# Last mixture of a conv-attention hybrid: tokens on partitions, gates as per-partition scalars

### What does this kernel compute?

```python
def _L3_ffn_ref(x, Ins_tk, gate_w, expert_w, expert_b, gamma_w, beta_w, rmod_w):
    xf = x.reshape(-1, L)                                   # 8192 tokens x 128
    ins = Ins_tk[0]
    logits = xf @ gate_w + jnp.mean(ins @ rmod_w, axis=0)   # 8 experts
    probs = jax.nn.softmax(logits.astype(jnp.float32), axis=-1)
    rw, sel = jax.lax.top_k(probs, TOP_K)                   # TOP_K = 2
    combine = jnp.sum(jax.nn.one_hot(sel, E, dtype=rw.dtype) * rw[..., None], axis=1)
    gam = jnp.mean(ins @ gamma_w.T, axis=0)
    bet = jnp.einsum('nh,ehd->ed', ins, beta_w) / N_I
    eo = jnp.einsum('nl,eld->end', xf, expert_w) + expert_b[:, None, :]
    mod = gam[:, None, None] * eo + bet[:, None, :]
    out = jnp.einsum('ne,end->nd', combine, mod)
```

### What does the change do?

The expert product turns round. Before, the expert's weights were the stationary side and 512 gated tokens ran through, once for each expert. Now a block of 128 tokens is the stationary side and four experts' weights (512 columns) run through; a chunk is eight such units. VectorE multiplies each expert's 128 columns by that token's gate, a scalar of the partition, and adds them up in 32 steps, each waiting for the one before; in the tail two banks take turns. TensorE turns the sum back through an identity, on top of the bias product, in eight products of 128 columns. The factor gam goes into the weights once. The gates are no longer stored, spread through memory or spread by a product with ones. Between first mixture and third round, the loads of the update's operands are issued ahead of the store of the last tokens, and value loads have their own semaphore, waited for at the first weighing of a group.

```diff
-FE_STEPS = {**{e: (f"mul{e}",) for e in range(E)}, **{e + 1: (f"mix{e}", f"mul{e + 1}") for e in range(E - 1)}, E: (f"mix{E - 1}",), E + 1: ("bias",),
-            E + 2: ("out",)}
+FE_STEPS = {**{2 * u: f"unit{u}" for u in range(2 * CT)}, 4 * CT + 1: "turn", 4 * CT + 2: "out"}
...
-                c = 2 * (b - 2)
-                put_fe(here, 1, c)
-                for e in range(E):
-                    here.setdefault(12 + e, []).append(("fl", c + 1, f"load{e}"))
-                put_fe(here, 35, c + 1)
+                for h in range(2):
+                    put_fe(here, 1 + 32 * h, 2 * (b - 2) + h)
             for h in range(2):
                 put(here, 18 + 21 * h, "ff", 2 * (b - 1) + h, FF_STEPS)
-            for e in range(E):
-                here.setdefault(46 + e, []).append(("fl", 2 * (b - 1), f"load{e}"))
...
-        bc3 = weights[:, 0:4096].rearrange("p (e t) -> p e t", t=CH)
+        mixed = [weights[:, v * CH:(v + 1) * CH].rearrange("p (k d) -> p k d", k=CT) for v in range(2)]
+        gates3 = weights[:, 1024:1024 + NCH * CT * E].rearrange("p (c k e) -> p c k e", c=NCH, k=CT)
...
+        def unit_bank(c, u):
+            return scores[1][:, 0:CH] if c >= NCH - 4 and u % 2 else s1[:]
...
+        GROUP_LOADS = {"plain": 12, "hash": 14, "update": 12}
...
-                sp.dma_start(v_op[g].rearrange("p k h e -> p (k h e)"), src[(b * GROUPS + g) * 128:(b * GROUPS + g + 1) * 128, :]).then_inc(loaded[g], 16)
+                sp.dma_start(v_op[g].rearrange("p k h e -> p (k h e)"), src[(b * GROUPS + g) * 128:(b * GROUPS + g + 1) * 128, :]).then_inc(values_in[g], 16)
...
-            keep_tokens(B - 1)
             for g in range(GROUPS):
                 load_group(2, 0, g)
+            keep_tokens(B - 1)
...
-                elif stage == "ff" and step == "store":
-                    if c != ON_CHIP:
-                        pool.wait_ge(f_set, c + 1)
-                        pool.dma_start(weight_dram[:, c * CH:(c + 1) * CH], f_lane(c).scaled).then_inc(weight_out, 16)
-                elif stage == "fl":
-                    e = int(step[4:])
-                    pool.wait_ge(weight_out, 16 * (loads_before(c) + 1))
-                    if c:
-                        pool.wait_ge(f_mix, (loads_before(c) - 1) * E + e + 1)
-                    pool.dma_start(bc3[:, e, :], weight_dram[e:e + 1, c * CH:(c + 1) * CH].partition_broadcast(128)).then_inc(bc3_in, 16)
...
-                    if step.startswith("mul") and c == ON_CHIP:
-                        e = int(step[3:])
-                        for ahead in (0, 1) if e == 0 else (e + 1,):
-                            if ahead == 0:
-                                pe.wait_ge(f_set, c + 1)
-                                pe.wait_ge(one_hots_set, 1)
-                            elif ahead > 1:
-                                pe.wait_ge(f_mix, c * E + ahead - 1)
-                            if ahead < E:
-                                mm(gate_bank[ahead % 2], one_hots[:, ahead, :], first_lane.scaled).then_inc(gate_ps, 1)
-                    elif step.startswith("mix"):
-                        e = int(step[3:])
-                        if e == 0 and c:
+                    if step.startswith("unit"):
+                        u = int(step[4:])
+                        k, half = u // 2, u % 2
+                        apart = c >= NCH - 4
+                        if u == 0 and c:
                             pe.wait_ge(f_out, c)
-                        pe.wait_ge(f_mix, c * E + e + 1)
-                        mm(s1[:], w3[:, e, :], mixed[e % 2][:], start=(e == 0), stop=False).then_inc(f_used, 1)
-                    elif step == "bias":
-                        mm(s1[:], bias3, gate_t[c % 2], start=False, stop=True).then_inc(f_ps, 1)
+                        if u > apart:
+                            pe.wait_ge(f_acc, c * 2 * CT + u - apart)
+                        mm(unit_bank(c, u), att[:, c * CH + k * 128:c * CH + (k + 1) * 128],
+                           w3[:, half * 4:(half + 1) * 4, :].rearrange("p e d -> p (e d)")).then_inc(f_y, 1)
+                    elif step == "turn":
+                        pe.wait_ge(f_acc, (c + 1) * 2 * CT)
+                        for k in range(CT):
+                            here = s1[:, k * 128:(k + 1) * 128]
+                            mm(here, bias3, gate_t[c % 2][:, k * 128:(k + 1) * 128], start=True, stop=False)
+                            ins = mm(here, mixed[c % 2][:, k, :], mat("ident"), start=False, stop=True)
+                        ins.then_inc(f_ps, 1)
...
+                if (qq, kt) == (0, 0):
+                    pe.wait_ge(values_in[g], 16 * (r * B + b + 1))
...
+                        link(dve.tensor_copy(gam_row, s0[:, 72:72 + E]))
+                        for e in range(E):
+                            dve.tensor_scalar(w3[:, e, :], w3[:, e, :], gam_row[:, e:e + 1], None, ALU.mult)
...
-                        dve.tensor_scalar(gate_t[c % 2], bank[0:E, :], 1.0, None, ALU.mult)
-                        if 0 < c < NCH - 1:
-                            dve.wait_ge(weight_out, 16 * c)
-                        dve.tensor_scalar(lane.scaled, bank[0:E, :], gam, None, ALU.mult).then_inc(f_set, 1)
+                        dve.tensor_copy(gates3[:, c, :, :], little[:, 4, :, :])
+                        dve.tensor_scalar(gate_t[c % 2], bank[0:E, :], 1.0, None, ALU.mult).then_inc(f_set, 1)
...
-                    if step.startswith("mul"):
-                        e = int(step[3:])
-                        if c == ON_CHIP:
+                    if step.startswith("unit"):
+                        u = int(step[4:])
+                        k, half = u // 2, u % 2
+                        if u == 0 and c > 1:
+                            dve.wait_ge(f_ps, c - 1)
+                        dve.wait_ge(f_y, c * 2 * CT + u + 1)
+                        into, ps = mixed[c % 2][:, k, :], unit_bank(c, u)
+                        for i in range(4):
+                            e = half * 4 + i
+                            y, gate = ps[:, i * 128:(i + 1) * 128], gates3[:, c, k, e:e + 1]
                             if e == 0:
-                                for x in range(E):
-                                    ins = dve.tensor_scalar(one_hots[:, x, :], mats[0:E, M["ones"], :], mats[0:E, M["ident"], x:x + 1], None, ALU.mult)
-                                ins.then_inc(one_hots_set, 1)
-                            dve.wait_ge(gate_ps, e + 1)
-                        elif e == 0:
-                            dve.wait_ge(bc3_in, 16 * E * (loads_before(c) + 1))
-                        if c * E + e > 1:
-                            dve.wait_ge(f_used, c * E + e - 1)
-                        gates = gate_bank[e % 2] if c == ON_CHIP else bc3[:, e, :]
-                        dve.tensor_tensor(mixed[e % 2][:], part(att, c), gates, ALU.mult).then_inc(f_mix, 1)
+                                ins = dve.tensor_scalar(into, y, gate, None, ALU.mult)
+                            else:
+                                ins = dve.scalar_tensor_tensor(out=into, in0=y, scalar=gate, in1=into, op0=ALU.mult, op1=ALU.add)
+                            if i < 3:
+                                link(ins)
+                        ins.then_inc(f_acc, 1)
+                        dve.wait_ge(f_acc, c * 2 * CT + u + 1)
```

The tail's plan becomes:

```diff
+    for i, step in enumerate(FF_STEPS.values()):
         for h in range(2):
-            tail.setdefault(12 + i, []).append(("ff", NCH - 2 + h, step))
-    put_fe(tail, 13, NCH - 3)
-    put_fe(tail, 26, NCH - 2)
-    for e in range(E):
-        tail.setdefault(25, []).append(("fl", NCH - 1, f"load{e}"))
-    put_fe(tail, 38, NCH - 1)
+            tail.setdefault(20 + 2 * i, []).append(("ff", NCH - 2 + h, step))
+    for i, step in enumerate(FE_STEPS.values()):
+        tail.setdefault(22 + 2 * i, []).append(("fe", NCH - 3, step))
+    put_fe(tail, 50, NCH - 2)
+    put_fe(tail, 70, NCH - 1)
```

More of the change, by code:

```diff
@@ L135, in put_fe @@
     def put_fe(into, base, c):
-        for off, steps in FE_STEPS.items():
-            for step in steps:
-                into.setdefault(base + off, []).append(("fe", c, step))
+        for off, step in FE_STEPS.items():
+            into.setdefault(base + off, []).append(("fe", c, step))
     start = {}
@@ L224, in side_plan @@
     put_fe(tail, 0, NCH - 4)
-    for e in range(E):
-        tail.setdefault(e + 1, []).append(("fl", NCH - 3, f"load{e}"))
-    for i, (off, step) in enumerate(FF_STEPS.items()):
+    for i, step in enumerate(FF_STEPS.values()):
         for h in range(2):
-            tail.setdefault(12 + i, []).append(("ff", NCH - 2 + h, step))
-    put_fe(tail, 13, NCH - 3)
-    put_fe(tail, 26, NCH - 2)
-    for e in range(E):
-        tail.setdefault(25, []).append(("fl", NCH - 1, f"load{e}"))
-    put_fe(tail, 38, NCH - 1)
+            tail.setdefault(20 + 2 * i, []).append(("ff", NCH - 2 + h, step))
[3 more added lines that the diff above has]
+    put_fe(tail, 70, NCH - 1)
```

(27 more changed lines are left out.)

### Where does the old version spend its time?

How to read it: one execution, slowest core, us unless ns; L and a number is a source line. 1 busy time by engine, 2 the same in 40 slices (tenths; PEclk the granted TensorE clock), 3 DMA queues, 4 the chain that set the end, 5 groups by cost and what they waited for, 6 DMA issues and landing times. The chain is left out here.

```text
span 4566.7 us, 172950 instructions
## 1 busy us (share of the span) xinstructions
PE 4266.9 (93%) x78949; PEld 2396.8 (52%) x78950; DVE 1968.6 (43%) x4098; ACT 3229.5 (71%) x3613; POOL 490.8 (11%) x827
## 2 busy tenths in 40 slices
PE   5999999999989999997999999999999998888887
PEld 2555555555554444443555566666666664444442
DVE  4555443555446556653444543222222223333333
ACT  3787777777883333324888899999999996556650
POOL 1111111000000000000111111000000001111111
PEclk7999999999999999998999999999999999999997
DMA  5443333222223132323333343333333334344432
GB/s 131 120 120 105 104 90 111 79 70 70 77 68 56 50 76 62 73 63 68 98 103 111 116 117 107 97 100 95 97 98 96 96 98 95 91 91 98 99 86 50
DMA packets 183249, 414.97 MB, mean 91 GB/s; under 512 B 37664, under 2 KB 39730, under 8 KB 181932
## 3 DMA queue, kind: packets, MB, share of 16 engines
q1 hardware_dynamic: 132748, 255.94, 20.4%
q0 software_dynamic: 49760, 147.89, 13.2%
HBM read 283.11 MB, written 95.40 MB: 83 GB/s over the span
## 5 line engine op out<-in xcount | busy, mean ns | idle before, releaser
L1022 ACT ACTIVATE ring<-scores 128x1024 f32<-128x1024 f32 x3072 | 2892.2, 1032 | 721.0 <-PE scores L869 715.6
L869 PE MATMUL scores<-ops 96*32 96x256 bf16 (+1 forms) x49152 | 1931.7, 277 | 128.3 <-ACT ring L1022 66.2
L884 PE MATMUL acc<-ring,vop 128*32 128x256 f32 x24576 | 1900.7, 382 | 40.5 <-issue 40.2
L869 PEld LDWEIGHTS scores<-ops 96*32 96x32 bf16 (+1 forms) x49152 | 1088.4, 96 | 1259.6 <-ACT ring L1022 955.9
L884 PEld LDWEIGHTS acc<-ring,vop 128*32 128x32 f32 x24576 | 725.8, 112 | 54.5 <-issue 39.9
L1420 DVE STREAM_TRANSPOSE tq<-acc 128x512 f32<-128x512 f32 x192 | 137.3, 715 | 981.4 <-PE acc L884 901.1
L1046 ACT ACTIVATE ring<-scores,spare 128x512 f32<-128x512 f32 x256 | 175.0, 687 | 493.3 <-PE scores L678 493.1
L678 PE MATMUL scores<-att,weights 128*128 128x512 f32 x1024 | 462.3, 594 | 6.8 <-DVE ring L1503 5.9
L678 PEld LDWEIGHTS scores<-att,weights 128*128 128x128 f32 x1024 | 192.4, 190 | 249.2 <-issue 239.5
L1503 DVE SCALAR_TENSOR_TENSOR ring<-scores,spare,ring 128x512 f32<-128x512 f32 x256 | 190.1, 750 | 282.9 <-ACT ring L1046 282.6
L580 POOL DMA_DIRECT2D att<-anorm x320 | 159.8, 505 | 1260.6 <-DVE anorm L1429 1257.2
(11 more groups left out here) (275 smaller groups left out, 2527.6 us busy)
## 6 DMA issues: line engine op xcount, KB each, us to landing
ops<-qp_scratch SPq DMA_DIRECT2D x672, 128.0 KB
ops<-kp_scratch SPq DMA_DIRECT2D x480, 128.0 KB
qp_scratch<-q_parts POOLq DMA_DIRECT2D x96, 384.0 KB, 4.0
ops<-gate_scratch SPq DMA_DIRECT2D x128, 256.0 KB
weights<-weight_scratch POOLq DMA_DIRECT2D x120, 256.0 KB, 8.9
val_scratch<-vst POOLq DMA_DIRECT2D x96, 256.0 KB, 4.4
vop<-val_scratch SPq DMA_DIRECT2D x48, 512.0 KB
vop<-ktok_scratch SPq DMA_DIRECT2D x48, 512.0 KB
```

What stands on the lines that cost most here:

```text
L869: ins = pe.matmul(into[c:c + 32, j * QW:(j + 1) * QW], k_op[g][0:K, j, kt * 128 + c:kt * 128 + c + 32], q_op[g][0:K, j, qq * QW:(qq + 1) * ...
L884: ins = pe.matmul(acc[hf][32 * j:32 * j + 2 * D, lo:lo + QW], v_op[g][:, kt, j, :], ring[:, w % RINGS, j * QW:(j + 1) * QW], start=(kt == ...
L1022: act.activation(vtile[:] if item is None else ring[:, w % RINGS, :], scores[n % 2][:], ACT.Exp, scale=ROUND_SCALE[r]).then_inc(probs_read ...
```

### How fast was the old version?

| | before |
|---|---|
| time of the profiled execution, us | 4568.42 |
| its span, us | 4566.7 |
| TensorE busy, share of the span | 4266.9 us, 93% |
| ScalarE busy | 3229.5 us, 71% |
| VectorE busy | 1968.6 us, 43% |
| mean granted clock of TensorE | 0.975 |
| last round, 4060 to 4160: TensorE, VectorE, ScalarE busy of 100 us; granted clock | 89.94, 36.14, 61.06; 0.95 |
| the same in an update round, 3660 to 3760 | 99.82, 27.74, 95.39; 1.00 |
| last mixture, tokens times gates on VectorE, 128x512 | 0.69 us |
| gates, one-hot step on VectorE, 128x8 | 0.28 us |

### What was expected?

It took TensorE and ScalarE to bound the first attention rounds, TensorE the last. Gains of 17 + 33 + 15 + 10 less 18 made 57 us, with other clock dips 67, hence 4497 us, range 4455 to 4540.

### What happened to the run time?

Faster: a run takes 1.7% less time than it did.

| | before | after |
|---|---|---|
| median of the executions, us | 4564.84 (4551.13 to 4566.53) | 4484.41 (4480.49 to 4486.84) |
| ratio, after to before | | 0.9826, 95% interval 0.9808 to 0.9843 |
| span of the profiled execution, us | 4566.7 | 4485.1 |
| start and first round (a) | 734.6 | 733.6 |
| hash round (b) | 645.4 | 634.2 |

The stages are cut at rows that both traces have: the starts of the 192 transposes with which VectorE drains attention's sums (a ends at the first of the hash round, b at its last; c runs from there to the last add of the first mixture, d from that add to the first transpose of the third round, e ends at the first transpose of the last round, f at the last of all). Of the 81.6 us, 52.0 came in the last round, 21.6 at the turn, 11.2 in the hash round and 1.0 ahead of it; the tail gave 4.1 back.

The account below looks back on a forecast made before the run.

Parts of the forecast that it names:

- its largest term: Last round: without the spreading loads, 33 us of stops, 15 us of lowered clock and 10 us of other dips go.
- the sign of a third: Tail: the prediction had it 10 us shorter.
- 33 us of TensorE's stops: Last round: of 38.0 us in twelve stops named issue, read as instruction fetch held up by broadcasts, 33 us go.
- 15 us of lowered clock: Last round: the clock lowered around the stops recovers with the broadcasts gone, some 15 us less.
- 10 us of other dips: Part of the other dips in the clock should vanish too, raising the total gain from 57 to 67 us.
- the eight products that turn the sum back: Last round: one 1.12 us bias product becomes eight, estimated 2.2 us; plus 13 us over twelve chunks.
- new waits: Last round: TensorE waits about 5 us more for VectorE's 32 dependent steps a chunk.
- Forecast minus 17 us: Turn from second mixture to attention: operand loads go out earlier, taking 17 us off TensorE's wait of 18.96 us.
- 20 us off for chunk 14: Tail: chunk 14's gate products go and VectorE's 12.5 us sets the pace, minus 20 us.
- a wait for the last spreading load: Tail: waiting for the last broadcast goes away, minus 4 us.
- VectorE's longer chain: Tail: it holds the other three chunks and the interleaved gates, plus 14 us.
- The length of VectorE's step: Expert product: each of 32 dependent steps estimated at 0.39 us, 12.5 us a chunk.

### Why was the prediction right, and where its steps missed?

The forecast was 4497 us, and 4484.4 was measured, inside the range of 4455 to 4540. The total came out well, in part by luck: the mechanism of its largest term is borne out, but the sizes of two terms, the sign of a third and a gain that it left out were off and partly cancelled.

**Main cause: the spreading of the gates through memory, in the last round.** In the old kernel each expert's gates were spread over all partitions by a load of 256 KB, 104 of them in the last round. The prediction took 33 us of TensorE's stops, 15 us of lowered clock and 10 us of other dips off for them, 58 in all. With those loads cut to one partition in the old kernel and nothing else changed, the kernel took 4484.9 us instead of 4558.2, 73.3 less, and in the profiled executions its last round took 80.1 us less: 47.1 us of TensorE's stops are gone, and the same TensorE instructions were busy 32.7 us less, for the time at half clock went from 88 to 20 us. The mechanism was right, the sum mis-sized by 22 us. Of the stops, only the twelve ahead of weighing products were counted (38.0 us), and three more ahead of other products had 9.1 us. Of the clock, one stop was looked at, and in the trace the clock is at half right behind ten of the fifteen.

How a load stops TensorE is read at one of them. TensorE stands 5.76 us with its inputs ready:

```profile
3914.72 0.59 PE L884 MATMUL acc<-ring,vop 128*32 128x256 f32 x1 [5.76 <-issue]
```

The queues ahead of its end (packets, MB, share of the 16 engines), first all that ran from 3895 to 3911, then from 3911 to 3914:

```profile
q0 software_dynamic: 682, 2.25, 71.2%
q1 hardware_dynamic: 229, 0.39, 7.5%
```

```profile
q1 hardware_dynamic: 159, 0.25, 41.4%
q0 software_dynamic: 37, 0.11, 17.8%
q8 instruction: 1, 0.02, 3.0%
```

For 16 us the spreading loads (q0) take 71.2% of the engines and no instruction packet is among the transfers, though 97 of them, 16 KB each, come in the round, one every 8.0 us. Then one comes, from 3911.88 to 3913.33, and 1.4 us later TensorE goes on. So it is everywhere: in the packed traces each of the 15 stops ends 1.35 to 1.70 us after the end of such a packet, and with the 24 stops of the three other kernels that have these loads it is 1.0 to 1.75 us. The Trainium skill, on the page "Runtime: NRT & Kernel Launch", section "Instruction fetch mechanics", says that each engine fetches its next block of 16 KiB through its own DMA queue and that this is mostly hidden. It is hidden in the kernel after, where the last round has no such stop, and it was not in the old one: 47 us of 770. That the stops end with a late instruction packet is thus shown by the traces, and that the loads make it late by the cut; how the two meet in the queues no run here shows. Nor is it settled why the same loads, added to the new kernel, cost it only 16 us of its last round in one arrangement and 9 us in another, though the longest distances between two instruction packets are 16 and 17 us there, or why, issued six attention steps later in the old kernel, they made 28 us of stops and 23 us of late values. What is shown is that the loads cost the old kernel 73 us by the medians (80 in the profiled last rounds), that the place of a burst changes which transfer suffers, and that the cost of the traffic can't be read from its bytes.

**The new expert step costs more than forecast.** The prediction charged 13 us for the eight products that turn the sum back, and 5 us for new waits. The old step without its spreading took 689.8 us for the last round, the new one 717.9. The price is 28.1 us: TensorE is busy 34.1 us longer (690.5 us and 656.3) and waits 6 us less. The mis-sized term is the way back through the identity. Its products start every 0.42 us at full clock, so eight take 3.3 us and not the 2.2 us of the estimate; less the 1.0 us of the one bias product, over twelve chunks, that alone is 28 us of busy time. The rest of the 34.1 fits the clock, for which the prediction charged nothing: the new round has 44 us at half clock where the old step alone had 20, up to 12 us of work. Two profiles of kernels with the same last round have 34 and 41 us at half clock and rounds of 713.2 and 716.3 us, so some 5 us of the price differ between executions. The 5 us of new waits did not come: TensorE's waits for the gating steps went from 17.2 to 15.6 us, those for ScalarE from 15.7 to 9.4, and 2.2 us behind another step of VectorE are new.

**The turn into the third round.** The prediction had the first scores wait for the update's operand loads, because the store of the last tokens is issued ahead of them. Forecast minus 17 us, measured minus 21.6. The wait of 18.96 us went down to 0.8 us, and the granted clock in the ten microseconds with the first scores is 1.00 where it was 0.60. With the store alone put back ahead of the loads the kernel took 4508.8 us, 24.4 more, and the wait was back with 17.1 us. This step was right.

**The values' own semaphore is missing from the prediction.** The hash round got 11.2 us shorter: before, TensorE's first scores of a group waited 11 times, 6.9 us in all, for values that they don't read. With the values alone put back on the common semaphore, 4.1 us of these waits returned, the round took 5.7 us more and the kernel 4491.4 us, 7.0 more. The rest of the round's gain stays open.

**The tail was forecast 10 us shorter and came out 4.1 us longer.** Here the prediction's step failed. It took 20 us off for chunk 14 and 4 us for a wait for the last spreading load, and added 14 us for VectorE's longer chain in the other tail chunks. Chunk 14 lost its gate products as foreseen, but gained 14.2 us from its first product to its output (32.6 to 18.4), not 20, for VectorE's eight units are 12.4 us and the products that turn back another 3.9. Chunk 14's old products had run at half clock, one in 2.0 us. Chunk 15 went from 11.8 to 21.3 us. The stretch of chunks 12, 13 and the last gates grew by 8.2 us (44.8 to 53.0). The length of VectorE's step was right (0.39 us forecast; 0.350 us busy and 1.54 us for a unit of four); what failed is the size of its price in the tail, where it has nothing to hide behind. For the three other chunks it was put at 10 us net (14 less the 4 of the wait), and it was 17.7 us.

Terms against each other: forecast 17 + 58 - 18 + 10 = 67, measured 21.6 + 80.1 - 28.1 - 4.1 + 12.2 (the hash round and what lay ahead of it) = 81.7. Errors of 22 us in the last round's loads, 10 in the new step, 14 in the tail, 12 in the hash round and 5 at the turn partly cancelled; the 80.1 and the 28.1 are from single profiled executions.

### What carries over to other kernels?

Look for waits named "issue" on the busiest engine, and lay the DMA share and the granted clock beside them: traffic that nobody waits for can stop an engine whose inputs are all there, and here the lowered clock added 33 us to 47 us of stops. Replace a spread through memory by a per-partition scalar if the engine that applies it has room, and count the way back: small products with weight loads of their own cost what the timeline shows from start to start, not their columns. A semaphore that counts two kinds of loads makes the first reader wait for both, and in a stretch where all work stands behind a handful of loads, their place in the queue is the time.

### What did the runs show of the hardware?

- 104 spreading loads of 256 KB each, for which TensorE showed no wait in the last round, cost it 80 us of 770 in the profiled executions: 47 us in 15 stops of up to 5.8 us, and 33 us of longer work, with 88 us at half clock instead of 20.
- All 39 stops named "issue" in the last rounds of the four kernels with these loads ended 1.0 to 1.75 us after a 16 KB instruction packet had come in; in the one looked at, none had come for 16 us, twice the mean distance.
- The same 104 loads, added to a kernel with another order of instructions, cost 9 to 16 us of its last round, and 10 to 20 us of the whole time by the medians (18 to 26 by the ratios to the kernel before), with a DMA share over 0.8 for about as long as before.
- Moving the bursts by six attention steps (about 9 us, from 770 us for 512 steps) exchanged 19 us of instruction stops for 23 us of waits for values.
- fp32 products of 128 columns with a weight load each start every 0.42 us at 2.4 GHz and every 0.72 us at 1.2 GHz; one of 512 columns starts after 0.85 to 1.05 and after 2.0 us.
